# Two graph layers on one core: the dense step with one first product, the first product's squares on ScalarE, and the residual's scaling on VectorE

## The chip, the cores and the metric

The kernel runs on one core of a Trainium2 chip. The metric is the device time of one launch in microseconds (us). Five engines work on the core side by side: TensorE (PE, with its weight loads PEld), VectorE (DVE), ScalarE (ACT), GpSimd (POOL) and SyncE (SP), which here only issues DMAs. Each engine goes through its own instructions in order; between engines there are semaphores.

## What is computed

The reference has 50,000 nodes of 128 numbers (x), 12,500 edges sorted by their destination, and two layers, each added to its input and followed by a layer norm without weights:

```python
# layer 0
pooled = relu(LN((x[src] * (1 + softplus(coeff) * edge_weight)) @ pool_w + pool_b) * g_p + b_p)
aggregate = maximum(segment_max(pooled, dst), 0)
h = relu(LN(concat([x, aggregate]) @ final_w + final_b) * g_f + b_f)
x1 = LN(x + h)
# layer 1: relational convolution with 8 bases and 16 relations, mean over a node's edges
out = LN(x1 + (concat([agg, x1]) @ weight + bias))
```

Most nodes have no edge. For them the aggregate is zero, and layer 1 keeps only its root weight.

## The kernel before, in words

The work is one program in two stages. Stage A (lines 266 to 677 and 891 to 999) treats all 50,000 nodes as if they had no edge, in 98 dense groups of 512 nodes (CH = 4 parts of 128), and beside each dense group one tile of 128 edges (also 98). Behind them come 25 edge groups, which compute the nodes that have edges once more, now with their aggregate, and scatter the results over the dense ones. Stage C (step_c in each engine's block) does layer 1's message part for the edges, in pairs of tiles. The change touches stage A.

Stage A is a pipeline of steps written out by hand: in step c each engine runs the same function step(i, c), which does its part for group c - k, where k is that part's place in the pipeline. is_dense(c, k), is_group(c, k) and is_tile(c, k) ask whether group or tile c - k exists. run_steps unrolls the first 8 steps and those around the border to the edge groups, and loops over the rest, 8 steps a pass. The order inside a step is the order of each engine's queue. Waits are on counts of semaphores (pe_b, dve_t and so on), which rise by one for each step.

A dense group c goes through these parts before the change:

- SP loads its rows (L279), one step ahead, into one of 4 slots; the wait in front (L291) is for the residual sum that read the slot last. SP also stores the gathered destination rows (L307), x1 (L324) and out (L330).
- GpSimd gathers the source and destination rows of a tile of edges (L364, L368; in the trace both are L357), two steps ahead.
- TensorE transposes four parts of x and the tile's source rows (L498). ScalarE copies all five to SBUF (xT, L628).
- TensorE forms the first product twice: into bank HD with the centred weight (L474), and into bank HG with weight and bias already multiplied by gamma (L491). Each has a bias matmul over 512 columns (L459) and four fp32 matmuls of 128 x 128 (L462). It also multiplies the tile's rows by the pooling weight (HE, L487).
- VectorE takes variances with bn_stats from HD (L902), scales the pooled product with the edge's scale and adds the bias (hp, L906), takes its bn_stats (L920), and turns moments into 1/variance in a chain of small lines (L877, L878, L950, L883, L957, L888, reciprocal L965), in which the bn_stats of the residual (L940) stand. ScalarE takes the square root (L640). The weights are centred, so the first product has mean zero and only its variance is needed.
- VectorE scales the pooled rows (L974), adds relu(h) and x (residual sum, L924), and scales all 512 columns of HG by 1/deviation in one line (L986), which raises dve_t.
- GpSimd adds the pooled layer's beta (L389) and the final layer's beta over 512 columns (L393, which waits for dve_t and raises pool_b).
- TensorE transposes the pooled rows (L483); VectorE scans them with a running maximum within a destination (L916).
- x1, the residual's layer norm, is a scale and a shift per row: three parts on ScalarE (L654), the fourth on GpSimd (L381).
- TensorE transposes x1 (L508), ScalarE copies it and adds one (L644), TensorE multiplies it by root weight plus identity (L514); ScalarE squares the result with a row sum (L661) and scales it into out (L669).

In an edge group VectorE scales the first product in four lines that multiply by gamma as well (L990), adds beta itself (L932), and GpSimd scatters the four parts of x1 (L412).

VectorE's lines that run in setup, beside the first steps, are those in the table beside (L871): L829 and L830 in step 2, for example, work on the degrees of the nodes. L868 turns the edges' relations of 8 tiles into one-hot rows, every eighth step.

## Time and profile before

| | us |
|---|---|
| three runs | 1100.12, 1107.54, 1105.13 |
| median | 1105.13 |
| the profiled execution's own time | 1095.83 |
| its span, first to last instruction | 1094.0 |
| TensorE, VectorE, ScalarE, GpSimd busy in the span | 951.2, 836.5, 613.4, 767.8 |
| mean granted clock of TensorE, as a share of 2.4 GHz | 0.922 |

The dense steps reach to about 560 us, the edge groups to about 745, stage C to the end. A row of the timeline gives the start and the duration of an instruction, or of several of one kind; neighbours on one engine overlap by some hundredths in the records. "x8" for four fp32 matmuls means that each has two passes. Busy time says which engine is full in a stretch; the chain says what the end waited for.

### The profile page before, as it was taken

The numbers are of one execution on the slowest core, as the hardware profiler recorded it, in microseconds if no ns is written. First come the engines' busy times: TensorE is split into PE (matmuls) and PEld (weight loads), VectorE is DVE, ScalarE is ACT, GpSimd is POOL, SyncE is SP. The second block draws the span as 40 slices with busy tenths as digits, with TensorE's granted clock in tenths as the row PEclk, the third lists the DMA queues.
The fourth block names the chain that finished last, engine by engine and source line by source line (L and its number), as shares of the span: only waits on it lengthen the run. The fifth ranks groups of instructions, "written<-read, shape, count | busy, mean of one in ns | idle before, by whom it ended". The sixth has DMA issues, their size and how long they took to land.

```text
span 1094.0 us, 24831 instructions
## 1 busy us (share of the span) xinstructions
PE 951.2 (87%) x6322; PEld 783.2 (72%) x6322; DVE 836.5 (76%) x3370; ACT 613.4 (56%) x2194; POOL 767.8 (70%) x798
## 2 busy tenths in 40 slices
PE   4799999999999999999997577666997888888993
PEld 3677888788888888888876566555776776677772
DVE  5989989899899899999886566652766666766674
ACT  2278888888888888888897455542121111111121
POOL 5688888888888888888725556475465556565653
PEclk9799999999999999999998878766989889898997
DMA  6346656656656666656542222111011111111110
GB/s 188 82 140 190 190 184 186 189 178 190 190 188 200 179 192 193 189 182 189 188 153 87 65 65 75 55 44 35 23 31 34 32 33 38 34 39 34 43 35 24
DMA packets 80164, 125.38 MB, mean 115 GB/s; under 512 B 15661, under 2 KB 31239, under 8 KB 79990
## 3 DMA queue, kind: packets, MB, share of 16 engines
q1 hardware_dynamic: 62838, 94.59, 26.4%
q0 software_dynamic: 15744, 29.71, 11.2%
q10 hardware_dynamic: 1536, 0.56, 0.2%
q8 instruction: 18, 0.29, 0.1%
q14 instruction: 28, 0.23, 0.1%
HBM read 56.85 MB, written 70.48 MB: 116 GB/s over the span
## 4 chain that ended last, share of the span: by engine, by line
PE 48%; POOL 18%; issue 12%; DVE 8%; ACT 5%; another core or an unknown queue 5%; DMA 2%; DVEq 0%; ACTq 0%; POOLq 0%; SPq 0%
PE ps L558 13%; PE ps L462 11%; PE ps L514 5%; POOL work L393 4%; PE ps L573 4%; POOL work L381 4%; POOL rows L357 4%; POOL x_dst L357 4%; PE ps L498 3%; PE ps L459 3%; ACT work L654 2%; PE ps L508 2%; PE ps L583 2%; DVE work L1014 2%
## 5 line engine op out<-in xcount | busy, mean ns | idle before, releaser
L462 PE MATMUL ps<-w_cen,xT 128*128 128x128 f32 x1768 | 280.7, 296 | 0.0
L462 PEld LDWEIGHTS ps<-w_cen,xT 128*128 128x128 f32 x1768 | 231.0, 199 | 52.5 <-issue 52.5
L558 PE MATMUL ps<-work,w_cen 128*128 128x256 f32 x784 | 206.4, 421 | 0.7 <-issue 0.6
L558 PEld LDWEIGHTS ps<-work,w_cen 128*128 128x128 f32 x784 | 161.2, 211 | 31.8 <-issue 2.7
L357 POOL DMA_INDIRECT out_rows<-outb,scat_i x98 | 98.6, 1006 | 106.7 <-ACT outb L695 84.3
L654 ACT ACTIVATE work<-work,st 128x128 f32<-128x128 f32 x394 | 163.8, 485 | 0.2 <-DVE st L970 0.2
L685 ACT COPY xT<-ps 128x256 f32<-128x256 f32 x49 | 18.2, 372 | 252.8 <-remote 118.4
L357 POOL DMA_INDIRECT x_table<-work,scat_i x98 | 99.4, 1015 | 78.0 <-ACT work L654 53.1
L1014 DVE TENSOR_TENSOR work<-ps,xT 128x1024 f32<-128x1024 f32 x98 | 119.0, 1215 | 43.4 <-PE ps L573 22.9
L514 PE MATMUL ps<-w_cen,work 128*128 128x128 f32 x984 | 140.7, 288 | 4.7 <-ACT outb L669 2.8
L902 DVE BATCH_NORM_STATS2 bn<-ps 128x6 f32<-128x128 f32 x369 | 85.1, 286 | 74.9 <-remote 30.3
L514 PEld LDWEIGHTS ps<-w_cen,work 128*128 128x128 f32 x984 | 124.6, 199 | 17.1 <-issue 14.8
L393 POOL TENSOR_TENSOR work<-work,vec_raw 128x512 f32<-128x512 f32 x98 | 128.8, 1314 | 2.1 <-DVE work L986 0.7
L459 PE MATMUL ps<-bias,ones 3*128 3x512 bf16 x221 | 87.5, 396 | 42.1 <-issue 21.6
L357 POOL DMA_INDIRECT rows<-x_table,src_i x98 | 100.5, 1025 | 33.0 <-issue 29.3
L940 DVE BATCH_NORM_STATS2 bn<-work 128x6 f32<-128x128 f32 x492 | 121.3, 271 | 0.2
L357 POOL DMA_INDIRECT x_dst<-in_x,dst_i x98 | 99.1, 1012 | 30.0 <-issue 30.0
L381 POOL TENSOR_SCALAR work<-work,st 128x128 f32<-128x128 f32 x98 | 93.9, 958 | 36.8 <-DVE st L970 27.7
L644 ACT ACTIVATE work<-ps,one 128x512 f32<-128x512 f32 x123 | 84.3, 685 | 62.4 <-PE ps L508 44.3
L357 POOL DMA_INDIRECT rows<-in_x,src_i x98 | 103.1, 1052 | 19.2 <-issue 6.7
L628 ACT COPY xT<-ps 128x640 f32<-128x640 f32 (+1 forms) x123 | 84.4, 686 | 51.7 <-issue 26.8
L669 ACT ACTIVATE outb<-ps,st 128x128 f32<-128x128 f32 x392 | 113.1, 394 | 0.0
(139 smaller groups left out, 1736.1 us busy)
## 6 DMA issues: line engine op xcount, KB each, us to landing
rows<-in_x SPq DMA_DIRECT2D x97, 256.0 KB
x_table<-work SPq DMA_DIRECT2D x97, 256.0 KB
out_rows<-outb SPq DMA_DIRECT2D x97, 256.0 KB
x_dst_table<-x_dst SPq DMA_DIRECT2D x98, 64.0 KB
rows<-x_dst_table SPq DMA_DIRECT2D x24, 256.0 KB
y_root<-in_type_line SPq DMA_DIRECT2D x12, 192.0 KB
rows<-in_x,src_i POOLq DMA_INDIRECT x98
x_dst<-in_x,dst_i POOLq DMA_INDIRECT x98
```

The lines of the kernel that those rows point to most:

```text
L357: return pool.indirect_dma_start(*args, bounds_check=last_node, oob_is_err=False)
L381: pool.tensor_scalar(x1[:, b, CH - 1, :], hn[:, (s - 4) % SLOTS, CH - 1, :], st[:, 7, ROOT - 1:ROOT], st[:, 3, CH - 1:CH], ALU.mult, ALU.a ...
L393: pool.tensor_tensor(h, h, vec_raw[:, BET_F:BET_F + 1, :].broadcast_to([P, CH, D]), ALU.add).then_inc(S["pool_b"], 1)
L459: pe.matmul(bank, ones3[:, :], bias3[:, bias_row, :], start=True, stop=False, skip_group_check=True)
L462: last = pe.matmul(bank[:, cols(m, m + 1)], xT[:, 1 - b, m, :], w_cen[:, w, :], start=False, stop=not edge, skip_group_check=True)
L514: last = pe.matmul(Y[b][:, cols(m, m + 1)], x1T[:, 1 - b, m, :], w_cen[:, W_ROOT, :], start=True, stop=True, skip_group_check=True)
L558: last = pe.matmul(MT[b][:, 0:PAIR * D], w_cen[:, W_BASE + m, :], prod[:, b, m, :, :].rearrange("p t d -> p (t d)"), start=(m == 0), stop= ...
L654: last = nc.scalar.activation(x1[:, b, m, :], hn[:, (c - 4) % SLOTS, m, :], ACT.Identity, bias=st[:, 3, m:m + 1], scale=st[:, 7, RES + m:R ...
L669: last = nc.scalar.activation(outb[:, b, m, :], Y[1 - b][:, cols(m, m + 1)], ACT.Copy, scale=st[:, 7, ROOT + m:ROOT + m + 1])
L902: last = own.mark(dve.bn_stats(bn[:, m, :], bank[:, cols(m, m + 1)])) if m < CH - 1 \
L940: own.mark(dve.bn_stats(bn[:, RES + m, :], hn[:, (c - 3) % SLOTS, m, :]))
L1014: dve.tensor_tensor(prod[:, 1 - b, :, n, :], CB[n].rearrange("p (m d) -> p m d", m=NB), xT[:, 1 - b, n:n + 1, :].broadcast_to([P, NB, D]), ...
```

## The change

In the dense step:

- One first product in place of two: bias and four matmuls into bank H, and four VectorE lines that scale by 1/deviation and multiply by gamma (as in the edge groups), in place of HD, HG and the 512-wide line. This scaling runs one step later than before.
- The sums of squares of the first product (four parts) and of the pooled product come from ScalarE (Square with a row sum), not from VectorE's bn_stats. One VectorE line makes variances of all nine sums at the head of the step.
- The edge's scale goes to the source rows before their transposition, on GpSimd (scale_src); the pooled bias is added on TensorE by a small bias matmul, and so is the pooled layer's beta, in the transposition, which becomes a matmul with the identity that accumulates on it.
- x1 is scaled and shifted on VectorE, four tensor_scalar at the end of its step, in place of three on ScalarE and one on GpSimd.
- TensorE's order in a step is new: first product, transposes of x1, root product, pooled transposition, pooled product, transposes of the next x. ScalarE's copy of xT runs one step later. The residual and its bn_stats stand behind the small chain, one step later. SP's load waits for that residual.
- The first unrolled part has 12 steps in place of 8; the loop ends 4 steps earlier.

```diff
-    LOOP_A = 2 * SLOTS
+    LOOP_A = 3 * SLOTS
# SP, step
-                if is_group(c, -1) and c + 1 < DENSE - 1 and c != 1:
-                    need(sp, S["dve_v"], s - 2)
+                if is_group(c, -1) and c + 1 < SLOTS and c != 1:
                     load(i, c + 1)
...
+                if is_group(c, -1) and c + 1 >= SLOTS:
+                    sp.wait_ge(S["dve_v"], s - 2)
                     load(i, c + 1)
...
                 if is_dense(c, 4):
-                    sp.wait_ge(S["act_x"], s - 3)
-                    sp.wait_ge(S["pool_x"], s - 3)
+                    sp.wait_ge(S["dve_x"], s - 3)
# GpSimd
+            def gather(rows_of, table, columns, t):
+                return pool.indirect_dma_start(rows_of, None, table, by(columns, t))
...
+            def scale_src(t):
+                slot = t % SLOTS
+                pool.wait_ge(src_in[slot], 16 * (t // SLOTS + 1))
+                r = rows[:, slot, SRC, :]
+                pool.tensor_tensor(r, r, e_scale[:, t:t + 1].broadcast_to([P, D]), ALU.mult).then_inc(S["scaled"], 1)
...
             def step(s):
-                if pool_shares(s, 4):
...
-                    pool.tensor_scalar(x1[:, b, CH - 1, :], hn[:, (s - 4) % SLOTS, CH - 1, :],
...
-                if is_tile(s, 1):
-                    pool.wait_ge(S["dve_te"], s)
-                    pool.tensor_tensor(q, q, vec_raw[:, BET_P, :], ALU.add).then_inc(S["pool_p"], 1)
-                if is_dense(s, 1):
...
                 if is_tile(s, -2):
...
                     gather_dst(t)
+                if is_tile(s, -1):
+                    scale_src(s + 1)
+                if is_dense(s, 2):
+                    pool.wait_ge(S["dve_t"], s - 1)
+                    h = hn[:, (s - 2) % SLOTS, :, :]
+                    pool.tensor_tensor(h, h, vec_raw[:, BET_F:BET_F + 1, :].broadcast_to([P, CH, D]),
+                                       ALU.add).then_inc(S["pool_b"], 1)
# TensorE, step
-                    dense_products(HD, 0, W_TOP, 0).then_inc(S["pe_b"], 1)
...
-                    dense_products(HG, 1, W_GAM, 0).then_inc(S["pe_bg"], 1)
...
+                if is_group(c, 1):
+                    pe.wait_ge(S["act_a"], s)
+                    need(pe, S["dve_t"], s - 2)
+                    pe.matmul(H[1 - b], ones3[:, :], bias3[:, :], start=True, stop=False, skip_group_check=True)
...
+                if is_tile(c, 2):
+                    pe.wait_ge(S["dve_te"], s - 1)
+                if is_tile(c, 3):
...
+                    pe.matmul(PT, edge_beta3[:, :], ones3[:, :], start=True, stop=False, skip_group_check=True)
+                    pe.matmul(PT, pooled[:, 1 - b, :], ident[:, :], start=False, stop=True, skip_group_check=True) \
+                        .then_inc(S["pe_cp"], 1)
+                if is_tile(c, 1):
+                    pe.matmul(HE, ones3[:, :], pool_bias3[:, :], start=True, stop=False, skip_group_check=True)
+                    pe.matmul(HE, xT[:, 1 - b, SRC, :], w_cen[:, W_POOL, :],
+                              start=False, stop=True, skip_group_check=True).then_inc(S["pe_e"], 1)
+                if is_group(c, 0):
...
+                        pe.wait_ge(*((S["first_scaled"], 1) if c == 0 else (S["scaled"], s)))
...
# ScalarE, step: xT (c - 1), x1T (c - 6), Sqrt, out (c - 7), then
-                        last = nc.scalar.activation(x1[:, b, m, :], hn[:, (c - 4) % SLOTS, m, :], ACT.Identity,
...
+                if is_group(c, 1):
+                    act.wait_ge(S["pe_b"], s)
+                    squared(H[1 - b], 0).then_inc(S["act_h"], 1)
+                if is_dense(c, 6):
+                    act.wait_ge(S["pe_d"], s - 5)
+                    squared(Y[b], 1).then_inc(S["act_y"], 1)
+                if is_tile(c, 1):
+                    act.wait_ge(S["pe_e"], s)
+                    nc.scalar.activation(junk[:, 2 * CH, :], HE, ACT.Square, accum_out=squares[:, b, 2 * CH:2 * CH + 1]) \
+                        .then_inc(S["act_e"], 1)
# VectorE, step
+                if 2 <= c <= GROUPS + 3:
...
+                    own.mark(dve.tensor_scalar(st[:, 5, TOP:EDG + 1], squares[:, 1 - b, :], 1.0 / D, LN_EPS,
+                                               ALU.mult, ALU.add))
+                    at = moments(RES, TOP)
...
+                    own.need(variance(RES, TOP))
+                    dve.reciprocal(st[:, 6, :], st[:, 5, :]).then_inc(S["dve_q"], 1)
+                if is_tile(c, 4):
...
+                    dve.tensor_tensor_scan(agg_line[:, bass.ds((s - 4) * P, P)], same_prev[:, bass.ds((s - 4) * P, P)],
...
+                if is_group(c, 3):
+                    if is_dense(c, 3):
+                        dve.wait_ge(S["pool_b"], s - 2)
...
+                    dve.scalar_tensor_tensor(h, h, 0.0, rows[:, (c - 3) % SLOTS, 0:CH, :].rearrange("p c d -> p (c d)"),
+                                             ALU.max, ALU.add).then_inc(S["dve_v"], 1)
...
+                        own.mark(dve.bn_stats(bn[:, RES + m, :], hn[:, (c - 3) % SLOTS, m, :]))
+                if 2 <= c <= GROUPS + 3:
+                    dve.wait_ge(S["act_q"], s - 1)
+                if is_tile(c, 2):
...
+                    dve.scalar_tensor_tensor(pooled[:, b, :], HE, st[:, 7, EDG:EDG + 1],
+                                             vec_raw[:, GAM_P, :], ALU.mult, ALU.mult).then_inc(S["dve_te"], 1)
...
+                if is_group(c, 2):
+                    for m in range(CH):
+                        last = dve.scalar_tensor_tensor(hn[:, (c - 2) % SLOTS, m, :], H[b][:, cols(m, m + 1)],
+                                                        st[:, 7, TOP + m:TOP + m + 1], vec_raw[:, GAM_F, :],
+                                                        ALU.mult, ALU.mult)
...
+                    last.then_inc(S["dve_t"], 1)
...
+                if is_group(c, 4):
...
+                    for m in range(CH):
+                        last = dve.tensor_scalar(x1[:, b, m, :], hn[:, (c - 4) % SLOTS, m, :],
+                                                 st[:, 7, RES + m:RES + m + 1], st[:, 3, TOP + m:TOP + m + 1],
+                                                 ALU.mult, ALU.add)
...
+                    last.then_inc(S["dve_x"], 1)
+                if c % TYPE_TILES == SLOTS and is_tile(c, SLOTS):
+                    one_hot(i, c - SLOTS)
```

The lines that begin with # name the engine. In the edge steps x1, the squares and the orders above change in the same way; beta stays on VectorE there, and GpSimd's scatter waits for dve_x.

## Rows read from the trace of the kernel before

**Rows 1.** Stretches (columns: us, busy us (instructions) per engine, granted clock, DMA share, GB/s).

```profile
44.00:48.00 4.00, 3.03 (x14) 2.69 (x15) 3.94 (x11) 0.69 (x2) 3.53 (x5) 0.73 0.42 148
150.00:550.00 400.00, 394.79 (x2832) 326.12 (x2832) 363.57 (x1646) 344.69 (x1348) 350.63 (x371) 1.00 0.61 188
600.00:650.00 50.00, 32.24 (x219) 27.79 (x218) 29.04 (x134) 24.60 (x58) 29.71 (x30) 0.83 0.24 69
```

**Rows 2.** Chain that ended last, 280 to 320 us, its shares by line.

```profile
by line: POOL work L393 23.8%; POOL work L381 19.2%; POOL rows L357 18.5%; POOL x_dst L357 17.6%; issue 12.9%; POOL pooled L389 8.3%; POOLq L380 0.4%
```

**Rows 3.** Groups by line and form, 150 to 550 us, GpSimd.

```profile
L393 POOL TENSOR_TENSOR work<-work,vec_raw 128x512 f32<-128x512 f32 x75 | 98.7, 1316 | 1.0
L357 POOL DMA_INDIRECT rows<-in_x,src_i x73 | 75.9, 1040 | 11.0 <-issue 5.1
L357 POOL DMA_INDIRECT x_dst<-in_x,dst_i x73 | 73.4, 1006 | 22.3 <-issue 22.3
L389 POOL TENSOR_TENSOR pooled<-pooled,vec_raw 128x128 f32<-128x128 f32 x75 | 33.6, 448 | 0.0
```

**Rows 4.** Timeline (start, duration, engine, line), a dense step, ScalarE and TensorE.

```profile
303.34 0.26 ACT L661 ACTIVATE junk<-ps 128x128 bf16<-128x128 f32 x1
304.34 1.15 ACT L669 ACTIVATE outb<-ps,st 128x128 f32<-128x128 f32 x4
...
306.66 1.25 ACT L654 ACTIVATE work<-work,st 128x128 f32<-128x128 f32 x3
306.69 0.39 PE L459 MATMUL ps<-bias,ones 3*128 3x512 bf16 x1
...
308.04 0.33 PE L483 MATMUL ps<-ident,pooled 128*128 128x128 f32 x1
308.53 0.39 PE L459 MATMUL ps<-bias,ones 3*128 3x512 bf16 x1
...
311.81 0.38 PE L459 MATMUL ps<-bias,ones 3*128 3x512 bf16 x1
```

**Rows 5.** Timeline, the same dense step, VectorE.

```profile
305.85 0.43 DVE L940 BATCH_NORM_STATS2 bn<-work 128x6 f32<-128x128 f32 x2
...
306.30 0.34 DVE L974 SCALAR_TENSOR_TENSOR pooled<-hp,st,vec_raw 128x128 f32<-128x128 f32 x1
306.56 0.68 DVE L924 SCALAR_TENSOR_TENSOR work<-work,rows 128x512 f32<-128x512 f32 x1
...
309.26 0.47 DVE L916 TENSOR_TENSOR_SCAN agg_all<-same_prev,agg_all,ps 128x128 f32 x1
```

**Rows 6.** Timeline, VectorE, two early steps and an edge step.

```profile
17.94 0.18 DVE L877 TENSOR_TENSOR st<-bn 128x9 f32<-128x9 f32 x1
...
18.56 0.21 DVE L965 RECIPROCAL st<-st 128x9 f32<-128x9 f32 x1
...
29.38 0.23 DVE L830 TENSOR_SCALAR agg_now<-agg_now 98x128 f32<-98x128 f32 x1
...
658.98 1.12 DVE L990 SCALAR_TENSOR_TENSOR work<-ps,st,vec_raw 128x128 f32<-128x128 f32 x4
```

**Rows 7.** Timeline, the third step, GpSimd and VectorE.

```profile
27.93 1.27 POOL L393 TENSOR_TENSOR work<-work,vec_raw 128x512 f32<-128x512 f32 x1 [0.37 <-DVE work L986]
...
27.95 1.39 DVE L829 SCALAR_TENSOR_TENSOR agg_now<-agg_now,carry_col 98x128 f32<-98x128 f32 x1
```

**Rows 8.** Timeline, two dense steps, VectorE beside GpSimd.

```profile
302.45 0.73 DVE L868 TENSOR_SCALAR onehot<-y_root,rel_id 48x1024 int32 x1
302.62 1.70 POOL L393 TENSOR_TENSOR work<-work,vec_raw 128x512 f32<-128x512 f32 x1
...
304.46 1.04 POOL L357 DMA_INDIRECT rows<-in_x,src_i  x1
...
305.17 0.31 DVE L957 TENSOR_SCALAR st<-ysq 128x4 f32<-128x4 f32 x1
...
310.29 0.16 DVE L957 TENSOR_SCALAR st<-ysq 128x4 f32<-128x4 f32 x1
```

More of the change, by code:

```diff
@@ L167, in gnn_kernel @@
         xT = sb("xT", [P, 2, CH + 1, D])
-        hp = sb("hp", [P, D])
         pooled = sb("pooled", [P, 2, D])
@@ L426, in gather_x1 @@
                 for n in range(PAIR):
-                    indirect(rows[:, slot, n, :], None, x1_table[:, :], by(src_i, q * PAIR + n)) \
+                    gather(rows[:, slot, n, :], x1_table[:, :], src_i, q * PAIR + n) \
                         .then_inc(x1_in[slot], 16)
@@ L457, in step @@
                 slot, b = c % SLOTS, c % 2
-                def dense_products(bank, bias_row, w, edge):
-                    pe.matmul(bank, ones3[:, :], bias3[:, bias_row, :], start=True, stop=False,
-                              skip_group_check=True)
-                    for m in range(CH):
-                        last = pe.matmul(bank[:, cols(m, m + 1)], xT[:, 1 - b, m, :], w_cen[:, w, :],
-                                         start=False, stop=not edge, skip_group_check=True)
-                        if edge:
-                            last = pe.matmul(bank[:, cols(m, m + 1)], agg_now[:, 1 - b, m, :],
-                                             w_cen[:, W_BOT, :], start=False, stop=True, skip_group_check=True)
-                    return last
@@ L707, in _ @@
             own.mark(dve.memset(bn[:, :, :], 0.0))
-            own.mark(dve.memset(ysq[:, :, :], 0.0))
+            own.mark(dve.memset(squares[:, :, :], 0.0))
             own.mark(dve.memset(st[:, :, :], 0.0))
@@ L895, in step @@
                 b = c % 2
-                if c % TYPE_TILES == SLOTS and is_tile(c, SLOTS):
-                    one_hot(i, c - SLOTS)
-                if is_group(c, 1):
-                    dve.wait_ge(S["pe_b"], s)
-                    bank = HD if is_dense(c, 1) else H[1 - b]
-                    for m in range(CH):
-                        last = own.mark(dve.bn_stats(bn[:, m, :], bank[:, cols(m, m + 1)])) if m < CH - 1 \
-                            else dve.bn_stats(bn[:, m, :], bank[:, cols(m, m + 1)]).then_inc(S["dve_h"], 1)
@@ L918, in step @@
-                if is_tile(c, 1):
-                    own.need(hp_at)
-                    own.mark(dve.bn_stats(bn[:, SRC, :], hp[:, :]))
-                def residual_sum():
-                    h = hn[:, (c - 2) % SLOTS, :, :].rearrange("p c d -> p (c d)")
-                    dve.scalar_tensor_tensor(
-                        h, h, 0.0, rows[:, (c - 2) % SLOTS, 0:CH, :].rearrange("p c d -> p (c d)"),
-                        ALU.max, ALU.add).then_inc(S["dve_v"], 1)
-                stats_at = own.count
@@ L929, in step @@
-                if is_group(c, 2) and not is_dense(c, 2):
-                    h = hn[:, (c - 2) % SLOTS, :, :]
-                    dve.wait_ge(S["dve_t"], s - 1)
-                    beta_at = own.mark(dve.tensor_tensor(
-                        h, h, vec_raw[:, BET_F:BET_F + 1, :].broadcast_to([P, CH, D]), ALU.add))
-                def residual_stats(a, z):
-                    if is_group(c, 3):
-                        if a == 0:
-                            own.need(before_residual)
-                            dve.wait_ge(S["dve_v"], s - 2)
-                        for m in range(a, z):
-                            own.mark(dve.bn_stats(bn[:, RES + m, :], hn[:, (c - 3) % SLOTS, m, :]))
@@ L995, in step @@
                     last.then_inc(S["dve_t"], 1)
+                    if not is_dense(c, 2):
+                        h = hn[:, (c - 2) % SLOTS, :, :]
+                        dve.wait_ge(S["dve_t"], s - 1)
+                        own.mark(dve.tensor_tensor(
+                            h, h, vec_raw[:, BET_F:BET_F + 1, :].broadcast_to([P, CH, D]), ALU.add))
+                if is_group(c, 4):
+                    dve.wait_ge(S["dve_m"], s - 3)
+                    need(dve, S["pe_c"], s - 5)
+                    if is_dense(c, 6):
+                        dve.wait_ge(x1_stored[b], 16 * since(i, c, 4 + b, 2))
+                    elif is_group(c, 6):
+                        dve.wait_ge(x1_scattered[b], 16 * CH * since(i, c, DENSE + 4 + (b + DENSE + 4) % 2, 2))
+                    for m in range(CH):
+                        last = dve.tensor_scalar(x1[:, b, m, :], hn[:, (c - 4) % SLOTS, m, :],
+                                                 st[:, 7, RES + m:RES + m + 1], st[:, 3, TOP + m:TOP + m + 1],
+                                                 ALU.mult, ALU.add)
+                        if m < CH - 1:
+                            own.mark(last)
+                    last.then_inc(S["dve_x"], 1)
+                if c % TYPE_TILES == SLOTS and is_tile(c, SLOTS):
+                    one_hot(i, c - SLOTS)
                 if c in beside:
                     beside[c]()
-            run_steps(dve, PLAN_A, step, own, (15, 16))
+            run_steps(dve, PLAN_A, step, own, (16, 17))
             own = Chain(dve, S["c_own"])
```

288 lines of the change are left out of this document (109 added, 179 removed).

## The prediction

> **What bounds the kernel now.** I read the busy time by stretch first. From 150 to 550 us 75 dense steps run, 400/75 = 5.33 us each, with TensorE 394.8 us busy and its clock at the full 2.4 GHz; VectorE has 364, GpSimd 351, ScalarE 345 [rows 1]. Everything is near full, so I asked next for the chain. Between 280 and 320 us it is GpSimd's from end to end: x1's fourth quarter L381, the beta L393, the two gathers, the pooled beta L389, and 12.9% issue between them [rows 2]. L381 has 19.2% of the 40 us, over 7.5 steps 1.02 each; the others' means are 1.32, 1.04, 1.01 and 0.45 [rows 3], sum 4.84, and the rest to 5.33 is issue. TensorE is the second bound: from the bias at 306.69 to the same one of the next step at 311.81 it goes through without a stop, 5.12 us [rows 4]. A change must lighten both, and must not load the third engine, VectorE, beyond them.
>
> **What the change takes from these two.** GpSimd loses L381 and L389 (1.02 + 0.45) and gains one product of 128 columns with the edge's scale, priced by L389, its nearest row, at 0.45 (ends 0.3, its share at L393's rate per column, and 1.02): 4.84 - 1.02 = 3.82, with the issue gaps 4.35 a step. It stops being the bound. (The gather's lost bounds check I price at 0; its ends are the 0.04 between the two gathers of rows 3, either way.) TensorE loses the whole second product, bias and four matmuls: the first one, which is the same work, takes 306.69 to 308.04 = 1.35 [rows 4]. It gains two short bias matmuls (pooled bias and pooled beta), and the pooled transposition becomes a product: L483 and L487 take 0.49 together (308.04 to 308.53), I take 0.85 for them now; the ends are 0.5 and 1.3 (twice a whole bias, 0.39, more). Sum: 5.12 - 1.35 + 0.36 = 4.1. But its order becomes a ring: transposes, ScalarE's copy of xT (about 0.7, from the four pieces between 304.34 and 306.66, and two hand-overs: 0.9), product, x1's transposes, root product, pooled, next transposes. 4.1 + 0.9 = 5.0.
>
> **ScalarE.** It loses three x1 parts (1.25 for the three at 306.66) and gains four squares of the first product and one of the pooled one. Four squares go from 303.34 to 304.34, 0.25 each; squares, outb, xT, Sqrt and x1T fill 303.34 to 306.66 = 3.32 [rows 4]. New sum: 3.32 + 1.0 + 0.25 = 4.57, with the wait for the reciprocal and the Sqrt's own end some 4.85. Below 5.33.
>
> **VectorE, free of others.** Per step, in the new order, start to next start. The small chain: the new Square-to-variance line (0.08), then from the first moment at 17.94 to the reciprocal's start at 18.56, 0.62, and 0.2 to the next start: 0.89. Scan: 0.47 less the overlap of neighbours (0.08) = 0.39. Residual 0.68 and a hand-over to itself: 0.72. Four bn_stats, two being 0.43: 0.8. Pooled, 306.30 to 306.56: 0.26. The mean's line 0.08. Four first-product scalings: L990 does the same four in edge steps in 1.12, so 1.03 to the next start. x1, four tensor_scalar: nearest row L830, 98 columns, 0.23, so 0.15 to 0.19 each, 0.74 [rows 5, 6]. Sum 4.91. Gone are four bn_stats on PSUM, the pooled hp line with its bn_stats, and the 512-wide scaling L986: what goes is about what comes. The ends of this sum are 4.7 (x1 at 0.15 and bn_stats at 0.18 each) and 5.2 (x1 at the 0.26 of a scaling).
>
> So without any collision the step is the largest of 5.0 (TensorE's ring), 4.9 (VectorE), 4.85 (ScalarE), 4.35 (GpSimd): about 5.1, a gain of 0.23.
>
> **The collision.** The trace shows that VectorE and GpSimd exclude each other on SBUF. L829, two SBUF inputs of 98x128, starts 0.02 after GpSimd's L393 and takes 1.39; it ends 0.14 after L393 does, where L924, with two SBUF inputs as well, needs only 0.68 for 512 columns [rows 5, 7]. In the other order L868, a tensor_scalar with one input, stands in front of L393 and stretches it from 1.26 to 1.70 [rows 8]. A gather shuts out a tensor_scalar too: L957 at 305.17 takes 0.31 and ends with the gather begun at 304.46; at 310.29, when the gather is nearly over, 0.16 [rows 8]. Operations with PSUM inputs or one input (bn_stats) do not collide: the beta now runs beside L902 and L906 and costs VectorE nothing, because L902 follows the scaling L986 that releases it.
> In the new step the beta of GpSimd is released by the fourth scaling (dve_t), 0.1 later at the earliest, and the residual of the next step needs it. Between the two VectorE has x1's four tensor_scalar (0.74), the small chain (0.89; two-input lines) and the scan (0.39): only the scan and the reciprocal are free of the pair. Put dve_t at 0: the first tensor_scalar ends at 0.18, the beta holds the pair to about 1.32, the second ends at 1.46 as L829 did, the next step begins at 1.76. Free, it would begin at 0.65. Cost 1.1, step 4.91 + 1.1 = 6.0. If VectorE keeps the pair through x1, the beta gets it in the first pause of the small chain instead and holds the variance up: the same 1.1, or 0.75 if only the residual then waits. So 5.65 to 6.2; I take 6.0. GpSimd, at 4.35, always stands ready at dve_t, so this comes in every step. The relieved engines all have slack at 6.0, so nothing gives it back.
> The Trainium skill, ScalarE: Activation LUTs, section "Rules for kernel authors", wants a multiply and add on VectorE, not ScalarE; by it moving x1 is a gain. By the rows it is one per operation (L654 has three in 1.25, L830 takes 0.23), and a loss for the place where it is put.
>
> **Other parts.** SP's load of the next rows now waits for the residual of its own step (some 2 us into it: 0.89 + 0.39 + 0.68) and no longer for that of the step before; its data is needed at the end of the next step, over one step later. No row gives its landing: 0, and a few tenths a step if it is late, which TensorE's transposes would show. x1's store moves behind out's, and x1 waits for the store of two groups back, a full step: 0. Four more steps are unrolled at either end, and the first product's setup gets shorter but waits for the scaled first gather: -2 to +5, take 0. In the 25 edge steps x1 moves to VectorE too, where GpSimd scatters nearly all the time (29.7 of 50 us busy, rows 1); if a scatter shuts out a tensor_scalar as the gather does, each group loses 0 to 1 us: 0 to 25, take 8. The last stage is untouched.
>
> **Sum.** 88 steady steps x (6.0 - 5.33) = +59; edge +8; together +67 on the profiled execution's 1095.83 (span 1094.0 and 1.8 around it) = 1163. That execution lies 9.3 under the median of the runs, 1105.13; against the median I forecast 1172.
>
> **Rivals.**
> - No collision that lasts (VectorE wins each time and GpSimd fits the beta behind the scan): 5.1 a step, 88 x -0.23 = -20, 1085. For it: L957 at 310.29 has its 0.16 although a gather runs, and L924 at 306.56 has its plain 0.68. Against: the residual needs the beta, so it cannot be put off. It decides if beta and VectorE's two-input lines overlap without a pause. Chance 0.13.
> - The gathers collide too. The first gather follows the beta by 0.15, so it asks for the pair while x1's last two tensor_scalar stand waiting; by turns it takes the pair and holds x1 or the next Square-to-variance line for 0.95: step 6.95, 88 x 1.62 = +143, with edge +8 to 25, 1256 to 1273. For it: L957 at 305.17 ended with the gather. Against: four tensor_scalar back to back may get through first. Chance 0.23.
>   The Trainium skill, SBUF — State Buffer, section "Who interferes with whom", says that one-source operations in a two-port mode and any GpSimd operation exclude each other for the whole instruction, and that order of issue alone decides; by it this rival is as good as the forecast.
> - Only two-input lines are held: x1's tensor_scalar run beside the beta and the small chain waits for the rest, 0.4 to 0.6: step 5.5, +15, with edge +8, 1128. Chance 0.09.
> - TensorE's clock. At 6.0 TensorE works 4.1, 69%. At the start, from 44 to 48 us, where TensorE is busy 3.03 of 4, the granted clock was 0.73 of full, in the edge stage with 32.2 of 50 it was 0.83 [rows 1], so part of the time at 1.2 GHz. There the ring is 2 x 4.1 + 0.9 = 9.1; a third of the time at it adds 1.0 a step, +88: 1260. Against: the pauses are 1 us, those in the edge stage longer. Chance 0.10.
>
> **Numbers.** The forecast (5.65 to 6.2 a step, 1133 to 1195) has 0.45. Its own range: 1130 to 1200. The range for 8 in 10 leaves out the gain below and the extreme of the gathers above: 1105 to 1262. About 1% is what a measurement of this kernel can tell from no change. Faster by over 1% (under 1094): the first rival, 0.13. Within 1%: its edge and the low end of the two-input one, 0.08. Slower: 0.79.
>
> **What would show it.** Right: in the dense stage L393's successor stays at 1.15 to 1.3 us and one of VectorE's x1 lines, or a line of the small chain, has a maximum and a frequent value near 1.3 us where others have 0.25; the chain runs through VectorE and the beta; TensorE about 70% busy. x1's tensor_scalar free of neighbours 0.2 to 0.3. Squares at 0.25 spacing. Wrong: VectorE's two-input and x1 lines all at their free length and steps at 5.1; or x1 lines held by gathers (two long ones a step, 6.9); or a granted clock under 0.95 in the dense stage.

## The result, and the profile after

The changed kernel is slower: 1243.38 us, median of 10 runs, beside 1102.22 for the kernel before on the same chip. The ratio is 1.128 (95% interval 1.125 to 1.131), +141 us where +67 was forecast. The profiled execution after has a span of 1244.0 us, 150 more than that of before.

Where the 150 us are is read from the starts of the same lines, the beta and the edge groups' scatters. Before (count, shortest/median/longest in ns, first and last start):

```profile
L393 POOL TENSOR_TENSOR work<-work,vec_raw x98: 1252/1267/1715, 22.1 to 553.7; 128x512 f32<-128x512 f32 x98
...
L357 POOL DMA_INDIRECT x_table<-work,scat_i x98: 980/982/1481, 575.3 to 744.8; - x98
```

After:

```profile
L395 POOL TENSOR_TENSOR work<-work,vec_raw x98: 1268/1302/1312, 24.7 to 683.6; 128x512 f32<-128x512 f32 x98
...
L351 POOL DMA_INDIRECT x_table<-work,scat_i x98: 977/982/1475, 706.5 to 890.9; - x98
```

From the first to the last beta there are 97 steps, 5.48 us each before and 6.79 after: +127. From the first to the last scatter: +15. What follows the last scatter went from 349.2 to 353.1: +4. The rest, 4, lies at the start and between the stages. So the loss is the dense step's.

Busy time by stretch, after (us, busy us of each engine with its instructions, PEclk, DMA share, GB/s), as in [rows 1]:

```profile
core 0: us, PE busy (x) PEld busy (x) DVE busy (x) ACT busy (x) POOL busy (x), PEclk, DMA share, GB/s
...
150.00:550.00 400.00, 317.33 (x1883) 257.61 (x1881) 371.25 (x1355) 298.13 (x1460) 232.11 (x236) 0.85 0.48 147
272.00:278.50 6.50, 4.56 (x34) 3.66 (x33) 6.23 (x24) 5.12 (x28) 3.87 (x4) 1.00 0.49 145
275.00:281.00 6.00, 4.06 (x32) 3.34 (x30) 5.77 (x22) 4.67 (x25) 3.36 (x5) 0.98 0.57 164
281.00:288.50 7.50, 7.50 (x31) 6.42 (x31) 6.58 (x25) 4.29 (x24) 4.79 (x5) 0.50 0.48 157
```

All engines but one are relieved: TensorE from 394.8 of 400 us to 317, GpSimd from 351 to 232, ScalarE from 345 to 298. VectorE went from 364 to 371 while it did 59 steps in place of 75: 6.29 busy us a step, 4.85 before. The short stretches show the two faces of the dense step. At the full clock TensorE is busy 4.56 us of a whole step (the 4.06 at 0.98 of the clock are of a stretch shorter than a step) and VectorE goes from line to line; at 0.50 (1.2 GHz) TensorE is busy without a stop and VectorE waits. First the usual step, from the timeline (start, duration, engine and line; neighbours overlap):

```profile
start us, us, engine line op out<-in xcount [idle before <-releaser]
...
272.77 2.07 DVE L953 TENSOR_SCALAR work<-work,st 128x128 f32<-128x128 f32 x4
272.94 1.31 POOL L395 TENSOR_TENSOR work<-work,vec_raw 128x512 f32<-128x512 f32 x1 [2.16 <-DVE work L934]
274.39 1.04 POOL L358 DMA_INDIRECT rows<-in_x,src_i  x1
274.87 0.17 DVE L895 TENSOR_SCALAR st<-squares 128x9 f32<-128x9 f32 x1
...
275.57 0.24 DVE L904 RECIPROCAL st<-st 128x13 f32<-128x13 f32 x1
...
275.87 0.48 DVE L911 TENSOR_TENSOR_SCAN agg_all<-same_prev,agg_all,ps 128x128 f32 x1
276.27 0.76 DVE L917 SCALAR_TENSOR_TENSOR work<-work,rows 128x512 f32<-128x512 f32 x1
...
277.13 0.87 DVE L922 BATCH_NORM_STATS2 bn<-work 128x6 f32<-128x128 f32 x4
277.92 0.33 DVE L927 SCALAR_TENSOR_TENSOR pooled<-ps,st,vec_raw 128x128 f32<-128x128 f32 x1
278.18 0.15 DVE L930 SCALAR_TENSOR_TENSOR st<-st 128x4 f32<-128x4 f32 x1
278.25 1.12 DVE L934 SCALAR_TENSOR_TENSOR work<-ps,st,vec_raw 128x128 f32<-128x128 f32 x4
...
279.28 2.06 DVE L953 TENSOR_SCALAR work<-work,st 128x128 f32<-128x128 f32 x4
279.44 1.30 POOL L395 TENSOR_TENSOR work<-work,vec_raw 128x512 f32<-128x512 f32 x1 [2.16 <-DVE work L934]
...
281.38 0.17 DVE L895 TENSOR_SCALAR st<-squares 128x9 f32<-128x9 f32 x1
```

From one L895 to the next 6.51 us pass, and VectorE does nothing but go from line to line. By the starts: small chain with the reciprocal 1.00, scan 0.40, residual 0.86, bn_stats 0.79, pooled 0.26, mean 0.07, the four scalings 1.03, x1 2.10. x1 is the longest, and GpSimd's beta starts 0.17 after it. One of its four lines carries the loss, as the line's own view shows (count, shortest/median/longest in ns, first and last start):

```profile
L953 DVE TENSOR_SCALAR work<-work,st x492: 331/341/1314, 41.2 to 886.2; 128x128 f32<-128x128 f32 x164
```

A line of x1 takes 0.34 us, the held one 1.30. It is the second of the four, in each of the 86 dense steps from 100 to 680 us (1.29 to 1.31). Here it starts at 273.02 and ends 0.08 after the beta:

```profile
273.02 1.30 DVE L953 TENSOR_SCALAR work<-work,st 128x128 f32<-128x128 f32 x1
```

In the edge groups, where VectorE adds the beta itself, x1 goes through free, in 1.11 us for the four and 1.14 to the next line:

```profile
784.98 1.11 DVE L953 TENSOR_SCALAR work<-work,st 128x128 f32<-128x128 f32 x4
786.12 0.17 DVE L895 TENSOR_SCALAR st<-squares 128x9 f32<-128x9 f32 x1
```

GpSimd, which in [rows 2, 3] went from end to end, now has 3.94 us of work a step, 1.30 + 1.07 + 1.02 + 0.56, and waits 141.6/59 = 2.4 us of each step for the scalings that release the beta:

```profile
L395 POOL TENSOR_TENSOR work<-work,vec_raw 128x512 f32<-128x512 f32 x59 | 76.8, 1302 | 141.6 <-DVE work L934 141.6
L358 POOL DMA_INDIRECT rows<-in_x,src_i x59 | 62.9, 1065 | 8.9 <-issue 5.5
L351 POOL DMA_INDIRECT x_dst<-in_x,dst_i x59 | 59.9, 1016 | 18.0 <-issue 18.0
L372 POOL TENSOR_TENSOR rows<-rows,e_scale 128x128 f32<-128x128 f32 x59 | 33.0, 559 | 1.6
```

The second face: of the waits between 150 and 550 us, VectorE has one, for ScalarE's square of the pooled product, which stands at the end of TensorE's ring:

```profile
DVE st L895 <- ACT junk L653: 12.3, 15, 1.5
```

A quarter of the steps wait for it, as the one that ends at 288.52, after the stretch at 1.2 GHz. All 15 waits end a step whose granted clock was between 0.50 and 0.65. The 28 steps with at least 0.98 of the clock have a median of 6.52 us, so the usual step's length does not come from the clock. To put a size on both faces I took the starts of the reciprocal from the timeline, 150 to 550 us: of 58 distances from step to step the median is 6.52 and the mean 6.82 us (before: 5.34 and 5.36). Of the 0.30 between them 0.08 is the one-hot line (0.66 every eighth step), some 0.22 is the waiting for TensorE.

### The profile page after: what moved, and what is told of

Same layout as the page of the kernel before. It is cut to its first block and busy times, and to the rows that moved or that the text cites. A ratio compares the mean times of both kernels' runs of the same rounds, so it can differ in the third digit from the quotient of the medians.

```text
span 1244.0 us, 23796 instructions
## 1 busy us (share of the span) xinstructions
PE 952.0 (77%) x5734; PEld 776.5 (62%) x5734; DVE 986.5 (79%) x3502; ACT 649.0 (52%) x2979; POOL 681.4 (55%) x699
## 5 line engine op out<-in xcount | busy, mean ns | idle before, releaser
L641 ACT ACTIVATE junk<-ps 128x128 bf16<-128x128 f32 x884 | 232.3, 302 | 98.1 <-PE ps L464 47.0
L953 DVE TENSOR_SCALAR work<-work,st 128x128 f32<-128x128 f32 x492 | 228.7, 529 | 1.6 <-DMA x_table<-work,scat_i 1.5
L641 ACT ACTIVATION_READ_ACCUMULATOR junk<-ps 128x1 f32 x884 | 204.4, 235 | 0.0
L461 PE MATMUL ps<-w_cen,xT 128*128 128x128 f32 x984 | 195.4, 341 | 0.0
L461 PEld LDWEIGHTS ps<-w_cen,xT 128*128 128x128 f32 x984 | 161.3, 239 | 36.1 <-issue 36.1
L459 PE MATMUL ps<-bias,ones 3*128 3x512 bf16 x123 | 55.8, 453 | 149.3 <-ACT xT L612 129.4
L479 PE MATMUL ps<-w_cen,work 128*128 128x128 f32 x984 | 152.3, 306 | 0.0
L479 PEld LDWEIGHTS ps<-w_cen,work 128*128 128x128 f32 x984 | 143.4, 224 | 0.1
L934 DVE SCALAR_TENSOR_TENSOR work<-ps,st,vec_raw 128x128 f32<-128x128 f32 x492 | 138.0, 345 | 0.0
L459 PEld LDWEIGHTS ps<-bias,ones 3*128 3x128 bf16 x123 | 11.5, 93 | 180.3 <-ACT xT L612 133.3
L922 DVE BATCH_NORM_STATS2 bn<-work 128x6 f32<-128x128 f32 x492 | 107.4, 281 | 12.5
```

Of the source, the lines that this page charges most:

```text
L461: last = pe.matmul(H[1 - b][:, cols(m, m + 1)], xT[:, 1 - b, m, :], w_cen[:, W_TOP, :], start=False, stop=is_dense(c, 1), skip_group_check ...
L479: last = pe.matmul(Y[b][:, cols(m, m + 1)], x1T[:, b, m, :], w_cen[:, W_ROOT, :], start=True, stop=True, skip_group_check=True)
L641: last = nc.scalar.activation(junk[:, kind * CH + m, :], bank[:, cols(m, m + 1)], ACT.Square, accum_out=squares[:, b, kind * CH + m:kind * ...
L922: own.mark(dve.bn_stats(bn[:, RES + m, :], hn[:, (c - 3) % SLOTS, m, :]))
L934: last = dve.scalar_tensor_tensor(hn[:, (c - 2) % SLOTS, m, :], H[b][:, cols(m, m + 1)], st[:, 7, TOP + m:TOP + m + 1], vec_raw[:, GAM_F, ...
L953: last = dve.tensor_scalar(x1[:, b, m, :], hn[:, (c - 4) % SLOTS, m, :], st[:, 7, RES + m:RES + m + 1], st[:, 3, TOP + m:TOP + m + 1], ALU ...
```

## The experiments

Ratios are to the kernel before, run on the same chip. On the scale of the ratios the change is at 1.128. Periods are distances between starts of the reciprocal, 150 to 550 us.

| | ratio (95% interval) | median / mean period, us |
|---|---|---|
| the change | 1.128 (1.125 to 1.131) | 6.52 / 6.82 |
| bn_stats between scalings and x1 | 1.052 (1.045 to 1.058) | 5.64 / 5.83 |
| beta left out | 1.046 (1.040 to 1.053) | 5.48 / 5.84 |
| filler matmuls | 1.147 (1.140 to 1.154) | 6.60 / 7.09 |
| x1 ahead of the scalings | 1.151 (1.146 to 1.156) | 6.84 / 6.98 |
| beta on VectorE | 1.114 (1.107 to 1.121) | 6.28 / 6.57 |
| bias matmul ahead | 1.125 (1.119 to 1.132) | 6.52 / 6.65 |
| before + x1 on VectorE, last | 1.120 (1.113 to 1.127) | 6.77 / 6.90 |
| before + x1 on VectorE, early | 1.081 (1.076 to 1.086) | 6.16 / 6.46 |
| before + a quarter of x1 on VectorE | 0.998 (0.994 to 1.001) | 5.25 / 5.31 |
| before + that quarter on ScalarE | 1.008 (1.004 to 1.011) | 5.35 / 5.38 |

**The same instructions in another order.** The line of the mean (L930) moves along, to the place ahead of the bn_stats.

```diff
                                              ALU.max, ALU.add).then_inc(S["dve_v"], 1)
...
-                    for m in range(CH):
-                        own.mark(dve.bn_stats(bn[:, RES + m, :], hn[:, (c - 3) % SLOTS, m, :]))
...
                     last.then_inc(S["dve_t"], 1)
...
+                if is_group(c, 3):
...
+                    for m in range(CH):
+                        own.mark(dve.bn_stats(bn[:, RES + m, :], hn[:, (c - 3) % SLOTS, m, :]))
                 if is_group(c, 4):
                     dve.wait_ge(S["dve_m"], s - 3)
```

> The change with VectorE's order turned in one place: the four bn_stats of the residual and the line of the mean stand behind the first product's four scalings, ahead of x1, so that they lie beside the beta. No work is added or left out. Theory (the beta, released by the scalings, holds x1's second line for 0.98 us of each step): bn_stats and mean need 0.87 us and don't collide, so x1 waits 0.1 to 0.35 us instead of 0.98, its four lines take 1.2 to 1.5 us instead of 2.07, a step is 0.65 us shorter, 94 x 0.65 = 60, about 1183 us. Rival G (the gathers hold x1 as the beta does): x1 now meets the gather that follows the beta, takes 2 us again, time within 15 us of the change's 1243. Rival W (x1 costs 2.07 us wherever it stands): no gain either, but x1's lines are each 0.5 us long. Rival C (TensorE's ring at the lower clock sets the step): a gain of 20 us at most.

1159.15 us, 1103.64 for before in the same runs: the ratio falls from 1.128 to 1.052, some 84 us, with no work taken away. The timeline of one step:

```profile
303.50 0.86 DVE L945 BATCH_NORM_STATS2 bn<-work 128x6 f32<-128x128 f32 x4
303.60 1.27 POOL L395 TENSOR_TENSOR work<-work,vec_raw 128x512 f32<-128x512 f32 x1 [1.12 <-DVE work L927]
304.29 1.43 DVE L954 TENSOR_SCALAR work<-work,st 128x128 f32<-128x128 f32 x4
305.02 1.03 POOL L358 DMA_INDIRECT rows<-in_x,src_i  x1 [0.15 <-issue]
305.75 0.27 DVE L895 TENSOR_SCALAR st<-squares 128x9 f32<-128x9 f32 x1
```

The bn_stats read one SBUF operand and run beside the beta at their free 0.86. x1 has 1.43 in place of 2.07. The rivals G, W and C fall. The gain is larger than the theory's 60. A saving that was not in it is in the rows of the residual: from its start to the next line's 0.58 us pass, not 0.86. Of that 0.09 is its own duration (0.67 for 0.76). The line behind it no longer needs its result, which may be the rest.

**The beta left out.**

```diff
                     pool.wait_ge(S["dve_t"], s - 1)
...
-                    pool.tensor_tensor(h, h, vec_raw[:, BET_F:BET_F + 1, :].broadcast_to([P, CH, D]),
-                                       ALU.add).then_inc(S["pool_b"], 1)
...
-                        dve.wait_ge(S["pool_b"], s - 2)
+                        dve.wait_ge(S["dve_t"], s - 2)
```

> The change without the addition of the final layer's beta in the dense groups (this part of the computation is left out); GpSimd still waits for the scalings and then begins its first gather at once, beside x1. Theory: without the beta nothing holds x1, its four lines take 1.1 us, the step falls by 0.98 us, 94 x 0.98 = 92, about 1150 us; what then remains over 5.5 us a step is the waiting for TensorE. Rival G: the gather begins 0.2 us behind the scalings and holds x1 for up to 1 us as the beta did: x1 1.8 to 2.0 us, time within 20 us of 1243. Rival C: the step stays above 6.3 us although x1 is short.

1155.52 us; the median period is 5.48, 1.04 less than the change's 6.52. That is the price of the beta on GpSimd, forecast at 1.1: 0.94 of it lies in x1, and 0.09 in the residual, for a reason that was not isolated. A gather now starts beside x1:

```profile
305.49 1.36 DVE L950 TENSOR_SCALAR work<-work,st 128x128 f32<-128x128 f32 x4
305.85 0.97 POOL L358 DMA_INDIRECT rows<-in_x,src_i  x1 [2.35 <-DVE work L931]
306.65 0.21 DVE L892 TENSOR_SCALAR st<-squares 128x9 f32<-128x9 f32 x1
```

The next line starts 1.16 after x1's first, with a free x1 1.14. The gather lengthens only the last of the four: it takes 0.57 from 306.28 and ends, at 306.85, with the gather (306.82); in the 69 steps from 150 to 550 us it takes 0.56 to 0.58. So rival G falls as a price, though the gather does hold a line near its end.

**TensorE kept busy in its pauses.**

```diff
...
+                    for _ in range(2 if LOOP_A <= c and is_dense(c, 1) else 0):
+                        pe.matmul(H[1 - b], ones3[:, :], bias3[:, :], start=True, stop=False, skip_group_check=True)
                     pe.wait_ge(S["act_a"], s)
...
+                for _ in range(2 if LOOP_A <= c and is_dense(c, 1) else 0):
+                    pe.matmul(XT[:, 0:CH * D], ones3[:, :], bias3[:, :], start=True, stop=True, skip_group_check=True)
                 if is_tile(c, 2):
                     pe.wait_ge(S["dve_te"], s - 1)
```

> The change with four more bias matmuls of 512 columns in each dense step, whose results are overwritten: two ahead of the wait for xT, two ahead of the wait for the pooled rows, so that TensorE is busy in its two pauses. Theory: the granted clock in the dense stage, 0.85, rises to 0.97 or more, VectorE's waits for the squares (0.24 us a step) go, but x1 is still held: about 1220 us (1215 to 1235). Rival C (the low clock is the cause of the loss): with the clock up the step falls to 5.6 us, about 1130 us. If the extra matmuls don't raise the clock, each costs 0.6 us at 1.2 GHz and the time rises, up to 1280 us.

1266.89 us, slower than the change. TensorE was busy 374 of 400 us, and the granted clock did not rise: 0.83, 0.85 in the change. That part of the theory fell.

```profile
150.00:550.00 400.00, 373.58 (x2038) 267.55 (x2037) 356.73 (x1309) 287.74 (x1410) 220.33 (x227) 0.83 0.46 142
```

So this run did not bring the full clock; what a step takes there is read from the 28 such steps of the change, 6.52. The run shows what longer work in the ring costs at the low one: VectorE's wait for the pooled square grew from 12.3 us in 59 steps to 27.5 in 57. In the timeline from 300 to 307 us, at the full clock, x1 takes 2.05 here too.

**x1 on VectorE alone, in the kernel before.** GpSimd's quarter (L381) and ScalarE's three (L654) go; behind L986, the line that raises dve_t:

```diff
                     last.then_inc(S["dve_t"], 1)
+                if is_group(c, 4):
...
+                    for m in range(CH):
+                        last = dve.tensor_scalar(x1[:, b, m, :], hn[:, (c - 4) % SLOTS, m, :],
+                                                 st[:, 7, RES + m:RES + m + 1], st[:, 3, m:m + 1],
+                                                 ALU.mult, ALU.add)
...
+                    last.then_inc(S["act_x"], 1)
```

> The kernel before with one part of the change alone: x1's scaling and shift as four tensor_scalar on VectorE at the end of its step, behind the line that releases the beta, in place of three parts on ScalarE and one on GpSimd. Theory: VectorE gets its 4.85 us of work, x1's 1.14 and 0.98 of holding: 6.8 to 7.0 us a step, 92 x 1.55 = 143 over the kernel before, 1230 to 1260 us: as slow as the whole change. Rival W (no holding, x1 only adds its work): 5.95 us a step, 1160 us. Rival that the relief counts (GpSimd is free of 1.02 us, ScalarE of 1.25): 5.1 to 5.3 us a step, 1085 to 1105 us.

1238.08 us beside 1103.64. This one part costs nearly as much as the whole change, +134, and by the same picture:

```profile
300.99 2.06 DVE L980 TENSOR_SCALAR work<-work,st 128x128 f32<-128x128 f32 x4
301.15 1.31 POOL L384 TENSOR_TENSOR work<-work,vec_raw 128x512 f32<-128x512 f32 x1 [0.36 <-DVE work L962]
```

ScalarE then has 206 of 400 us and GpSimd 244: their relief is worth nothing here. The granted clock from 150 to 550 us is 0.93, where the change has 0.85, and the mean period is no shorter (6.90): the loss does not need the lower clock.

**The same, in a place without a beta.** The block stands behind the line of the mean (L970), ahead of the pooled rows.

> As the experiment with x1 alone on VectorE in the kernel before (1238 us), but its four lines stand behind the line of the mean, ahead of the pooled rows and of the line that releases the beta. Same work, other place. Theory: the 0.98 us of holding goes and the 1.14 us of work stay: VectorE 4.85 + 1.14 = 6.0 us a step, 92 x 0.66 = 61 over the kernel before, 1160 to 1175 us. Rival W (x1 costs 2.07 us wherever it stands): 1235 us. Rival G (a gather running there holds the lines as the beta did): 1210 us or more.

1174.84 us beside 1085.49, a ratio of 1.081: 0.039 less than with x1 last, so W and G fall for the kernel before as well. x1 is free in this step, although a gather ended 0.28 after its start; over 61 steps its first line takes 0.34 to 0.50, and the other three their free 0.34 to 0.35:

```profile
301.99 1.00 POOL L356 DMA_INDIRECT x_dst<-in_x,dst_i  x1 [0.30 <-issue]
...
302.71 1.11 DVE L956 TENSOR_SCALAR work<-work,st 128x128 f32<-128x128 f32 x4
303.74 0.35 DVE L964 SCALAR_TENSOR_TENSOR pooled<-hp,st,vec_raw 128x128 f32<-128x128 f32 x1
```

The theory's size was missed, +61 forecast and +89 measured: the shortest period is 5.90, the median 6.16, the mean 6.46. The waits show TensorE waiting 61 us in 62 steps for the pooled rows, which now come 1.1 us later; which part of the rest that is was not isolated.

**x1 ahead of the scalings.** In the change, x1's block and that of the four scalings change places.

> The change with x1's four lines ahead of the first product's four scalings in place of behind them, so that the small chain follows the release of the beta. Same work. Theory A (whoever asks first keeps the pair, and the beta comes in at the first pause): x1 takes 1.1 us, and the small chain is held by the beta instead, by 0.8 to 1.0 us, so a step stays at 6.3 to 6.5 us, 1225 to 1245 us. Theory B (the chain's short lines don't wait for the beta): the beta is done 1.4 us after its release, when the residual needs it, 5.5 to 5.6 us a step, 1150 to 1160 us.

1250.00 us beside 1085.49, ratio 1.151, slower than the change. Theory A's picture stands, line by line: L895, issued just ahead of the beta, takes 0.17, and the next, a line of 4 columns, is held for the beta's whole length.

```profile
299.99 0.17 DVE L895 TENSOR_SCALAR st<-squares 128x9 f32<-128x9 f32 x1
300.03 1.27 POOL L395 TENSOR_TENSOR work<-work,vec_raw 128x512 f32<-128x512 f32 x1 [2.29 <-DVE work L948]
300.07 1.26 DVE L865 TENSOR_TENSOR st<-bn 128x4 f32<-128x4 f32 x1
301.25 0.15 DVE L866 SCALAR_TENSOR_TENSOR st<-bn 128x4 f32<-128x4 f32 x1
```

In other steps it is L895 that is held: longest 1.24, mean 0.52, while L865 has a mean of 0.75. The forecast 1225 to 1245 was too low: 6.84 a step, not 6.3 to 6.5. From L895 to the scan 2.10 us pass in place of 1.00, so the holding costs 1.1, not 0.8 to 1.0; and x1's first line now waits 0.36 from the mean's start, whose result it needs (0.07 to the next line in the change).

**A quarter of x1 off GpSimd**, the bound of before, onto VectorE away from the beta, and onto ScalarE.

```diff
+                if pool_shares(c, 4):
...
+                    dve.tensor_scalar(x1[:, b, CH - 1, :], hn[:, (c - 4) % SLOTS, CH - 1, :],
+                                      st[:, 7, ROOT - 1:ROOT], st[:, 3, CH - 1:CH], ALU.mult, ALU.add) \
+                        .then_inc(S["pool_x"], 1)
```

> The kernel before, with only GpSimd's part of x1 (its fourth quarter, dense groups) moved to VectorE, in a place where no beta runs: behind the line of the mean, ahead of the pooled rows. Theory (x1 costs VectorE its own 0.28 us a quarter, and no holding away from the beta; GpSimd was the bound of before): GpSimd 4.84 - 1.02 and its issue gaps, 4.3; VectorE 4.85 + 0.28 = 5.13; TensorE 5.12: 5.15 to 5.25 us a step, 90 x 0.08 to 0.18 = 7 to 16 us less than before, 1088 to 1097. Rival (a line of x1 on VectorE is held by GpSimd wherever it stands): up to 0.7 us more, 5.6 to 5.8 us a step, 1130 to 1150 us.

> The kernel before, with GpSimd's quarter of x1 moved to ScalarE beside the other three. Theory (GpSimd was the bound, TensorE the second at 5.12): ScalarE 345/75 + 0.42 = 5.0, GpSimd 4.3, so 5.15 us a step, 90 x 0.18 = 16 us less than before, about 1088 us (1085 to 1097). Rival (ScalarE's order is late by the 0.42, since squares and outb stand behind x1): no change or some 10 us slower.

1082.67 and 1093.25 us beside 1085.49. On VectorE, without a beta beside it, the quarter costs nothing (0.998, an interval that holds 1), and the rival's 1130 falls; but the 7 to 16 us of gain that were forecast did not come either. The mean period fell by 0.05 only. TensorE, nearly as full as before, is the likely reason:

```profile
150.00:550.00 400.00, 391.83 (x2868) 328.32 (x2866) 385.03 (x1747) 346.99 (x1357) 308.06 (x297) 1.00 0.61 188
```

It is busy 391.8 of 400 us and GpSimd is down to 308. On ScalarE, where 16 us of gain were forecast, the quarter made the kernel slightly slower, the rival's case.

**More work on VectorE: the beta itself.** In the change, the dense groups take the edge groups' line, ahead of x1; GpSimd's beta and the residual's wait for it go.

```diff
-                    if not is_dense(c, 2):
+                    if True:
                         h = hn[:, (c - 2) % SLOTS, :, :]
                         dve.wait_ge(S["dve_t"], s - 1)
                         own.mark(dve.tensor_tensor(
                             h, h, vec_raw[:, BET_F:BET_F + 1, :].broadcast_to([P, CH, D]), ALU.add))
```

> The change with the beta of the dense groups added by VectorE, as the edge groups do, right behind the four scalings and ahead of x1, in place of GpSimd: VectorE gets a two-input line of 512 columns more in each step. Theory (the holding, not the work, is what x1 pays): VectorE's step is 6.5 - 0.98 for the holding + 0.6 to 0.65 for the line = 6.1 to 6.2 us, 94 x 0.35 = 33 less than the change, 1205 to 1215 us, a ratio to the kernel before near 1.095. Rival W (no holding, x1's 2.07 us are its work): 6.5 + 0.6 = 7.1, about 1300 us, a ratio near 1.18. Rival G (gathers hold the new line or x1): between 1215 and 1245.

1219.41 us beside 1097.71, ratio 1.114: VectorE has 0.61 us more to do in each step, and the kernel is faster than the change. x1 is free:

```profile
301.39 0.69 DVE L934 TENSOR_TENSOR work<-work,vec_raw 128x512 f32<-128x512 f32 x1
302.00 1.11 DVE L944 TENSOR_SCALAR work<-work,st 128x128 f32<-128x128 f32 x4
302.42 1.49 POOL L358 DMA_INDIRECT rows<-in_x,src_i  x1 [3.07 <-PE ps L495]
```

The gain, 16 us, is about half of the forecast: the median period fell by 0.24, not 0.35. The added line starts 0.37 after the last scaling's start (301.02), whose result it needs, where the next line of the change starts after 0.26; that is 0.11 which the forecast lacked. The time lies in rival G's range, but its reason falls, as the new line and x1 are free. The gather's 1.49 comes with the one-hot line, which runs in this step from 303.03 to 303.76: the gather takes 1.42 to 1.49 in the six such steps, and 0.97 to 1.08 in the other 55, beside the same lines of x1.

**The ring shortened.** The bias matmul L459 goes ahead of the wait for xT.

> The change with the first product's bias matmul issued ahead of TensorE's wait for xT, so that it lies in that pause: TensorE's ring is shorter by 0.31 us at 2.4 GHz, by 0.6 at 1.2. Theory (VectorE bounds the step at 6.5; TensorE adds 0.24 us a step on average, in the steps at the lower clock where VectorE waits for the squares): 5 to 15 us less than the change, a ratio to the kernel before of 1.115 to 1.124. Rival C (TensorE's ring sets the step): 0.3 to 0.6 us less in each step, 28 to 55 us, a ratio of 1.08 to 1.10. If the waits for the squares had no share at all: 1.128.

1233.05 us beside 1097.71, ratio 1.125. Rival C falls: the median period stays at 6.52. In its trace the waits for TensorE are shorter: 3.3 us in 3 steps for the pooled square, where the change has 12.3 in 15, and a mean period of 6.65 in place of 6.82. The times do not separate the two: the interval of the ratio holds the change's 1.128.

## Why the prediction was wrong in size, step by step

The sign, the place and the mechanism were those forecast; one term of VectorE's sum was too small, and another, the waiting at the low clock, was left to a rival and stood at nothing in the sum.

- **What bounds before.** GpSimd first, TensorE close behind at 5.12 (one step's stretch; 394.8 of 400 us [rows 1] are 5.26 of 5.33). That TensorE is close behind is borne out by the quarter on VectorE, with TensorE at 391.8 of 400 us. That GpSimd comes first is not: with GpSimd busy 308 of 400 us in place of 351, the mean period fell by 0.05.
- **What the change takes from these two.** GpSimd's work was forecast at 3.82 and is 3.94: this holds. TensorE's was forecast at 4.1 and is 4.56 in a whole step at the full clock, 0.46 too low. In the usual step this costs nothing, as VectorE does not wait there.
- **VectorE, free of others: 4.91. This step failed.** Free of the beta it is 5.48 (median with the beta left out, 5.2 at the upper end of the forecast). Of the 0.57, x1 has 0.42: 1.16 in place of 0.74. I priced its lines at 0.15 to 0.19 from L830's 0.23, as a line of 98 columns; but the 98 of its row [rows 6] are partitions, and it has 128 columns like x1. x1's lines take 0.34 and follow each other at 0.25, as the scalings do, which stood in the text only as the upper end. The small chain with the reciprocal has 0.12 more (1.01 for 0.89), the residual 0.05 (0.77 for 0.72). The scan, bn_stats, pooled rows, mean and scalings came as forecast.
- **The collision: 1.1 a step.** Measured 1.04, from 6.52 to 5.48. Nearly all of it falls on x1's second line, behind the first that was already under way, as worked out. The other place that it named, the small chain, takes the holding when x1 stands ahead.
- **TensorE's clock.** It was a rival with a chance of 0.10, as if it were one case or the other. It came in addition: a granted clock of 0.85, under the 0.95 that the prediction named as a sign against it, and 0.22 a step of waiting, not 1.0.
- **The sum.** 6.0 + 0.57 - 0.06 + 0.30 (0.22 of waits, and 0.08 of the one-hot line, which VectorE's sum left out) = 6.81; measured 6.82. Taken 88 times against 5.36: 128, where the forecast had 59. The edge groups cost 15 in place of 8.
- **The rivals.** No lasting collision, and two-input lines alone: x1, a one-input line, is held in the dense steps. The gathers too: its step, 6.95, lies near the measured 6.82, but for another reason; a gather beside x1 cost 0.02 of a step. So it is mostly luck that 1243 lies in the range for 8 in 10, whose upper part was there for the gathers and the clock. The Trainium skill, SBUF — State Buffer, section "Who interferes with whom", has a one-source line in a two-port mode and GpSimd shut each other out for the whole instruction, the first issued keeping the pair. By the rows of the beta this holds for x1's second line; L865, with two sources, is held in the same way. For the gather the runs show less: three of x1's four lines went through beside it in their free time.
- The Trainium skill, ScalarE: Activation LUTs, section "Rules for kernel authors", prefers VectorE for a multiply and add. Per line the runs agree, 0.28 us (four in 1.11) against ScalarE's 0.42 (three in 1.25) [rows 4]; for the kernel moving it cost 89 us even away from the beta, where VectorE already had 4.85 us of work in a step of 5.33.

A version that is faster than the kernel before was not found; the nearest is the kernel before with a quarter of x1 on VectorE, which can't be told from it. The change without x1's move was not run, so what its other parts are worth alone stays open.

## What to carry to other kernels

When a VectorE line releases a GpSimd operation on SBUF, look at what VectorE has right behind it: lines that the trace shows free beside that operation (here bn_stats) cost nothing there, and 84 us came from that order alone. Price a moved line by the distance between starts of lines of its width, not by scaling a duration. Relief of the bound is worth only the way to the second bound: add up all five engines, and TensorE once more at 1.2 GHz.

## What the runs showed of the hardware that was not expected

- A gather shuts VectorE out for a short part only, and not each time. With the beta left out, x1's lines beside it took 0.33 to 0.37 but for the fourth, 0.57, which started 0.43 into it and ended with it. In the reordered run L895 starts 0.73 into a gather of 1.03 and takes 0.27 in place of 0.17, ending with it; with x1 early in the kernel before, a first line that starts 0.53 to 0.64 into a gather takes 0.38 to 0.50 and ends 0.03 after it, and one that starts 0.72 into it is free. The other way round, x1's lines did not stretch a gather (0.97 to 1.08 beside them), but the one-hot line of 1024 columns did, to 1.42 to 1.49.
- With bias matmuls of three rows in its pauses TensorE was granted 0.83 of its clock over 400 us, 0.85 without them, and 1.00 in [rows 1], where the first product's fp32 matmuls were done twice. What decides between them these runs don't tell.
- A tensor_scalar of 128 fp32 columns from SBUF is no quicker than a line that reads PSUM: 0.25 and 0.26 between starts.
